# First tile projected ahead of the token product, with its columns loaded first and the energies and logits moved

**Profiler page.** How to read it: one execution, slowest core, us unless ns; L and a number is a source line. 1 busy time by engine, 2 the same in 40 slices (tenths; PEclk the granted TensorE clock), 3 DMA queues, 4 the chain that set the end, 5 groups by cost and what they waited for, 6 DMA issues and landing times.

```text
span 72.0 us, 1842 instructions; the slowest of 8 cores (70.3 to 72.0 us)
## 1 busy us (share of the span) xinstructions
PE 64.9 (90%) x746; PEld 45.6 (63%) x746; DVE 38.1 (53%) x116; ACT 30.2 (42%) x57; POOL 30.3 (42%) x44
## 2 busy tenths in 40 slices
PE   4998499999999999998999999999989899799740
PEld 4992446667578887774879767774554588675410
DVE  2030654997599779872993234520178868300260
ACT  0433072204754836068317175445524506279000
POOL 7100140300820051099999999999800004940000
PEclk9999999999999999999999999999999999999999
DMA  0986998999963000000000000000000000000022
GB/s 9 302 153 69 335 256 169 369 425 407 276 182 55 0 0 0 9 0 0 0 9 0 0 0 9 0 5 0 9 0 0 0 0 0 9 0 0 0 78 72
DMA packets 2810, 5.77 MB, mean 80 GB/s; under 512 B 457, under 2 KB 1233, under 8 KB 2674
## 3 DMA queue, kind: packets, MB, share of 16 engines
q1 hardware_dynamic: 2464, 5.45, 25.3%
q0 software_dynamic: 48, 0.13, 1.3%
q10 hardware_dynamic: 290, 0.07, 0.4%
HBM read 5.38 MB, written 0.27 MB: 79 GB/s over the span
## 4 chain that ended last, share of the span: by engine, by line
PE 76%; DMA 9%; DVE 4%; ACT 3%; issue 3%; SPq 1%; DVEq 0%
PE ps L925 11%; PE ps L918 10%; DMA xT<-in_xcol 9%; PE ps L1012 7%; PE ps L878 5%; PE ps L1017 5%; PE ps L1051 5%; PE ps L1185 4%; PE ps L1231 4%; ACT kphi L503 3%; PE ps L1227 3%; PE ps L1155 2%; PE ps L968 2%; PE ps L1038 2%; DVE res L852 2%
## 5 line engine op out<-in xcount | busy, mean ns | idle before, releaser
L503 ACT ACTIVATE kphi<-ps 128x1024 f32<-128x1024 f32 x8 | 8.2, 1030 | 11.3 <-PE ps L1017 11.3
L371 POOL TENSOR_TENSOR rs<-vw,mhalf 128x2 f32<-128x2 f32 (+1 forms) x5 | 3.8, 751 | 16.4 <-DVE vw L663 16.4
L401 POOL TENSOR_TENSOR ksum<-ksum,kphi 128x1024 f32<-128x1024 f32 x4 | 9.0, 2253 | 0.6
L918 PE MATMUL ps<-wkv,xT 128*128 128x512 f32 x16 | 7.6, 598 | 0.0
L678 DVE SCALAR_TENSOR_TENSOR kvt<-ps,sc,bkv 128x512 f32<-128x512 f32 x8 | 5.8, 746 | 2.3 <-PE ps L925 2.2
L925 PE MATMUL ps<-wkv_parts,x_parts 128*128 128x512 f32 x24 | 6.7, 413 | 0.0
L1012 PE MATMUL ps<-orf,ks 32*128 32x128 f32 x128 | 5.8, 296 | 0.1
L1012 PEld LDWEIGHTS ps<-orf,ks 32*128 32x128 f32 x128 | 4.3, 185 | 2.3 <-issue 1.5
L878 PE MATMUL ps<-xT,tokw 128*128 128x256 f32 x16 | 4.3, 390 | 1.2 <-DMA xT<-in_xcol 1.2
L1017 PE MATMUL ps<-orfw,ksq 32*128 32x128 f32 x128 | 5.1, 273 | 0.0
L859 PE MATMUL ps<-ones 128*128 128x128 f32 x18 | 4.2, 430 | 1.0 <-POOL ones L356 1.0
(11 more groups left out here) (145 smaller groups left out, 123.5 us busy)
## 6 DMA issues: line engine op xcount, KB each, us to landing
restw<-in_rest_w SPq DMA_DIRECT2D x1, 1348.0 KB, 10.9
xT<-in_xcol SPq DMA_DIRECT2D x4, 256.0 KB, 7.9
xh<-in_xrow SPq DMA_DIRECT2D x4, 256.0 KB, 8.2
kvw<-in_kv_w SPq DMA_DIRECT2D x1, 512.0 KB, 3.6
qryw<-in_qry_w SPq DMA_DIRECT2D x1, 384.0 KB, 9.1
outw<-in_out_w SPq DMA_DIRECT2D x1, 384.0 KB, 7.9
out<-res SPq DMA_DIRECT2D x2, 128.0 KB
tokw<-in_tok_w SPq DMA_DIRECT2D x1, 129.5 KB, 3.5
```

The source lines that it names most:

```text
L371: nc.gpsimd.tensor_tensor(rs[:, cols], vw[:, 1, cols], mhalf[:, cols], ALU.pow).then_inc(rstd_ready, 1)
L401: nc.gpsimd.tensor_tensor(ksum[0:r], a, kphi[0:r, slot(g), :, :, 0:P], ALU.add).then_inc(ksum_ready, 2 if before == 1 else 1)
L503: nc.scalar.activation(by_pair, ps[0:r, S_BANK:S_BANK + PPH, 0:KD * P].rearrange("p j (k m) -> p j k m", k=KD), ACT.Exp).then_inc(phi_read ...
L918: ins = nc.tensor.matmul(ps[:, rotation_bank(e), 0:2 * D], halves(xT_chunk(c))[:, k, tile_cols(g)], wkv[:, k, :], start=k == 0, stop=k == ...
```

**Starting point.**

| | before |
|---|---|
| time, median of 3 runs | 74.89 us (74.08 to 75.43) |
| profiled execution: its own time | 74.03 us |
| its span | 72.0 us, slowest of 8 cores (70.3 to 72.0) |
| PE busy | 64.9 us, 90% of the span |
| PE weight load busy | 45.6 us, 63% |
| DVE / ACT / POOL busy | 38.1 / 30.2 / 30.3 us |
| chain that ended last | PE 76%, DMA 9%, DVE 4%, ACT 3% |
| loads | 5.38 MB read |

**Computes.**

```python
h = tanh(x @ W1 + b1); energy = h @ W2 + b2            # token score
weights = softmax(energy over T = 1)
h = concat([x * weights, one_hot(x_txt) @ w], axis=1)  # 1024 image + 32 text rows, D = 256
z = layernorm(h)
q, k, v = split(z @ Wq.T + bq), split(z @ Wk.T + bk), split(z @ Wv.T + bv)   # 16 heads of 16
phi(y) = (exp(y @ orf.T / d_k**0.25 - |y|^2 / (2 sqrt(d_k))) + 1e-6) / sqrt(64)
out = (phi(q) @ (phi(k).T @ v)) / (phi(q) @ sum(phi(k)))
h = h + out @ Wo.T + bo
P = layernorm(h) @ U1;  H = gelu(P @ V1 + b1)
result = h + (H @ U2) @ V2 + b2
```

**Modification.** Four things move, and two warm-up products go. SyncE issues the columns of chunk 0 ahead of the token weights. TensorE projects tile 0 before it forms the token product of chunk 0; the energies of chunks 0 and 1 are formed between the two halves (k = 0 and k = 1) of the projections of tiles 1 and 2; the token product of chunk 2 stands between the turns of tiles 0 and 1. VectorE forms the logits of chunk 1 between the evictions of tiles 0 and 1. `keep_busy` gets 7 products of ones in place of 9. What is computed stays the same. `project` also waits for its columns itself.

```diff
--- before.py
+++ after.py
@@ -330,8 +330,8 @@
                 sp.dma_start(xh[:, chunk_cols(c), :], xrow[:, chunk_cols(c), :]).then_inc(x_in[c], 16)
 
             sp.dma_start(kvw[:], kv_w).then_inc(kv_in, 16)
+            load_cols(0)
             sp.dma_start(tokw[:], tok_w).then_inc(tok_in, 16)
-            load_cols(0)
             load_rows(0)
             load_cols(1)
             load_rows(1)
@@ -722,8 +722,8 @@
             image_statistics(1)
             scaled(0)
             project(("kv", 0))
+            logits(1)
             project(("kv", 1))
-            logits(1)
             weights(1)
             scales(1)
             scaled(1)
@@ -905,7 +905,7 @@
                 else:
                     pe.wait_ge(proj_ready, READY_OF[before])
 
-            def project(g):
+            def project(g, between=None):
                 e, c = ("kv", g), CHUNK_OF[g]
                 bank_free(e)
                 if c >= SPLIT_FROM:
@@ -913,7 +913,10 @@
                     pe.wait_ge(x_lo_ready, c - SPLIT_FROM + 1)
                     project_parts(ps[:, rotation_bank(e), 0:2 * D], g, wkv_parts)
                     return
+                pe.wait_ge(xT_in[c], 16)
                 for k in range(KD):
+                    if k == 1 and between is not None:
+                        energies(between)
                     pe.wait_ge(centred, k + 1)
                     ins = nc.tensor.matmul(ps[:, rotation_bank(e), 0:2 * D], halves(xT_chunk(c))[:, k, tile_cols(g)], wkv[:, k, :],
                                            start=k == 0, stop=k == KD - 1)
@@ -1072,21 +1075,19 @@
                     ins.then_inc(ksum_done, 1)
 
             pe.wait_ge(ones_set, 1)
-            keep_busy(9 * P)
+            keep_busy(7 * P)
             pe.wait_ge(warm_set, 1)
             spread_bias()
             mean_of(wkv_sum, wkv_added, ps[:, MEAN_BANK, 0:2 * D]).then_inc(mean_done, 1)
+            project(0)
             hidden(0)
-            project(0)
-            energies(0)
-            project(1)
+            project(1, between=0)
             hidden(1)
-            project(2)
-            energies(1)
+            project(2, between=1)
             pe.wait_ge(idn_in, 16)
             turn(0)
+            hidden(2)
             turn(1)
-            hidden(2)
             project(3)
             score(0)
             turn(2)
```

**Estimate beforehand.** The prediction took TensorE to bound the kernel from 8.11 to about 56 us. It summed 74.89 - 0.5 (earlier first projection) + 0.1 (later logits) to some 74.45 and predicted 74.4 us, range 73.5 to 75.3.

**Effect.** The kernel now needs 6.7% more time.

| | before | after |
|---|---|---|
| time, median of 5 runs | 74.48 us (74.08 to 75.43) | 82.88 us (79.3 to 84.07) |
| ratio | | 1.067, 95% interval 1.056 to 1.077 |
| profiled execution: its own time, span | 74.03, 72.0 us | 79.45, 77.4 us |
| PE busy | 64.9 us (90%) | 68.2 us (88%) |
| DVE / ACT / POOL busy | 38.1 / 30.2 / 30.3 us | 37.8 / 30.3 / 30.3 us |

The change made the kernel slower by 6.7%, about 5 us. One thing is needed to read the numbers: in some executions two neighbouring cores ran at a mean granted clock near 0.85 and ended some 4 to 9 us after the others, as in three of the five timed runs after the change (the ratio rests on the other two, 79.3 and 79.45 us); ratios and all that follows leave those executions out, and the median of 82.88 us holds them.

What follows compares the result with a forecast made beforehand.

Steps and rivals of the forecast that it cites:

- TensorE bounds the kernel from 8 us on, and a shift at its start carries to the end: From 8.11 to about 56 us TensorE runs almost without a break, so shifting the first product should carry to the end.
- The columns hold the first product, and projecting first gains 0.5 to 0.6 us: At the start, columns landing at 7.98 us hold the token product; projection 0 would start at 7.5 to 7.6, not 8.11.
- their time of 7.7 us: Before the first projection: the first half of the centred weights was expected to be there at about 7.7 us.
- The columns ahead of the token weights come sooner and cost nothing: In the opening loads: columns, spared 129.5 KB and one issue of some 0.4 us, land at about 7.5; no cost charged.
- Two warm-up products fewer bring the mean forward by up to 0.5 us: In TensorE's warm-up: dropping two products of about 0.47 us each lets mean and centring come up to 0.5 us earlier.
- The strongest way to the other side: Before the columns: a longer gap leaves TensorE at 1.2 GHz, adding 1.7 us, about 76.1; slower by over 2%: 0.08.
- The later energies and the logits between the evictions cost 0.1 us: At the first turns: logits some 0.3 us later and second logits between eviction halves, mostly hidden by TensorE; 0.1 us charged.
- the first energies, put at 11.4 us: After projection, product and half a projection: first energies at about 11.4 against 10.93 us, their logits some 0.3 later.

**Why the prediction was wrong.**

The forecast was 0.4 us gained, 74.4 us in a range of 73.5 to 75.3; the kernel became 6.7% slower. The main cause is that TensorE runs out of work before the bias row has landed (the 2 KB bias of keys and values, which the bias product, ahead of the mean, needs) and then does its first real products at the lower of its clock levels. The prediction's sum held no term for either. With the new order of loads and only 7 warm-up products, the warm-up ended at 4.34 us, all its passes at 240 ns, and the row came 0.95 to 2.79 us later. With 14 warm-up products and all else of the change kept, the same kernel lost 1.4% in place of 6.7%.

The loss of core 1 (the slowest after) up to its first score, from the traces before and after, adds up to the 5.66 us by which that score moved:

- The row: the bias product started at 6.80 in place of 5.50 us, 1.30.
- The clock: bias product and mean took 3.76 us together in place of 2.57, 1.19 more. The stretch from the first data product to the first score took 13.41 in place of 11.18 us, while on core 2 after the change, whose projection ran at full rate, it took 11.37; the 2.04 between 13.41 and 11.37 is the clock as well. Together 3.23 us.
- The order of products: 0.94 us of idling between mean and first projection, and 0.19 in that stretch (11.37 against 11.18). Together 1.13.

Point by point:

- *TensorE bounds the kernel from 8 us on, and a shift at its start carries to the end.* Right, in the other direction: 5.66 us at the first score, 5.6 in the span.
- *The columns hold the first product, and projecting first gains 0.5 to 0.6 us.* This step failed: the first data product came 3.43 us later on core 1 (11.50 in place of 8.07) and was held by the centred weights on all eight cores. It read one core's wait of 1.18 us as that of all. Before the change five of eight cores never waited for the columns; their token product followed the mean at once and filled the time in which VectorE centred the weights. With the projection first nothing stands there, and TensorE idled 0.95 us. With the order of products alone changed, the kernel lost 0.8 us (ratio 1.011). The prediction did say that the projection needs the centred weights, but took their time of 7.7 us from the core whose mean was among the earliest.
- *The columns ahead of the token weights come sooner and cost nothing.* The first half held: no core waited for the columns with only the loads reordered. The second failed: that kernel lost 1.9 us (ratio 1.026), since the bias row, loaded through another queue, came later. With 7 warm-up products, where TensorE idles for the row on every core and so shows when it landed, the bias product started at a median of 4.89 us under the old order of loads and 6.20 after the change; with 9 products and the new order of loads it started at 5.84 and 5.86 in two kernels. So the row came 0.95 to 1.3 us later. The 512 KB of weights did not: their sum was started at 4.20 to 5.29 us after the change and 4.34 to 6.11 before. What now goes ahead of the row is 256 KB where 129.5 KB did; at the 184 and 121 GB/s that core 1 moved in the two stretches from 4 to 6 us, the 126.5 KB more are some 0.85 us, an estimate of the right size. That the bytes ahead are the reason was only argued; that the load order is, was measured.
- *Two warm-up products fewer bring the mean forward by up to 0.5 us.* This failed, because the bias product ahead of the mean needs the row: the mean started at 8.64 us on core 1 in place of 7.21. The trace of before had it: three cores waited 0.31, 0.35 and 1.02 us for the row even with 9 products.
- *The strongest way to the other side: a lower clock, one projection at half rate, 1.7 us.* The mechanism was right in that the lower clock came. But the gap was ahead of the bias row and not of the columns, the term stood outside the sum, all outcomes slower by over 2% had a chance of only 0.08 together, and 1.7 us was too little (the clock's part on core 1 was 3.23). It struck the bias product on six cores, the mean on all eight and the whole first projection on four (3.64 to 3.75 us in place of 1.9), and the metric takes the slowest of eight.
- *The later energies and the logits between the evictions cost 0.1 us.* Too low: the stretch from the first data product to the first score took 11.37 to 11.38 us on the four cores that ran it at full rate after the change, and 10.91 to 11.49, at a median of 11.09, before, so some 0.3 us. (The sum 74.89 - 0.5 + 0.1 comes to 74.49 and stood as 74.45, and the first energies, put at 11.4 us, come to some 11.2 by the durations used; neither changes the outcome.)

The Trainium skill, "TensorE: Matmul & The Clock Gate", section "What's actually happening", says that "the default state is throttled, and activity releases the throttle". The traces agree: core 1 went from its 3.36 us warm-up through 2.46 us of idling into passes that took twice as long as at the higher level (3.75 us for the projection in place of 1.96), and with 14 warm-up products no core did. The Trainium skill, "DMA: Bandwidth & Descriptors", section "Queues, rings and completion order", says that a transfer's semaphore write lands only after every earlier write of its DMA engine, across the queues. That would let columns on one queue hold back a row on another; a row 0.95 to 1.3 us later is in line with it, and no run here tells it from a share of bandwidth.

What stays open is, first, which core keeps the low level. The length of the idling does not sort them: after the change core 6 idled 0.95 us and its whole projection took 3.64 us, while cores 3 and 7 idled 1.86 and 1.85 us and theirs took 1.96 and 1.95. Second, the clock's share: 3.23 of 5.66 us on core 1, but 5.2 of the 6.7 points came back with 14 warm-up products. Third, how the 3.4 us of the change with 9 warm-up products divide, since the loads (1.9) and the order of products (0.8) by themselves give 2.7, within the intervals. The kernel with the mean ahead of the bias product, 2.0% over the kernel before, takes the row off the path and keeps the clock up at once, so it confirms the pair and not the shares.

**What to carry to other kernels.**

Read a wait at the start of a kernel on every core before building on it: here the slowest core's 1.18 us for the columns was nothing on five of eight, while the row that ended up ruling was already late on three. A warm-up has to last until its last input is there, not until it usually is; two products saved 0.9 us of a warm-up and, with the row late, cost 2 points of time. A small transfer that heads a dependency chain should be watched when bulk loads are reordered, even on another queue, or the chain should be taken off it, as by forming the mean ahead of the bias product.

**What the runs showed of the hardware.**

- The granted clock in the records misses some low stretches. After the change, core 0 was granted 0.50 from 9 to 14 us and its first projection took 3.75 us; core 1's record says 1.00 from 12 to 14 us and its projection took 3.75 us too. The Trainium skill, "TensorE: Matmul & The Clock Gate", section "Seeing it yourself", says that the clock events in a trace have been "observed to be unreliable"; the durations agree with that.
- TensorE can fall as well as fail to rise. On core 0 after the change the bias product took 1.10 us, the higher level, after 2.79 us of idling, and the mean right behind it took 1.85 us, the lower one, which then lasted to about 15 us, although the engine was busy for nearly all of 11 to 14.
- Moving 256 KB ahead of 129.5 KB on SyncE's queue moved a 2 KB row on ScalarE's queue by 0.95 to 1.3 us at the median core (its product started at 4.89 us against 5.84, 5.86 and 6.20), while the 512 KB ahead of both came no later.
- The warm-up itself ran low. Its 14 passes took 3.35 to 3.36 us on all eight cores after the change, 240 ns each. The 18 passes before the change took 4.21 us on four cores, 234 ns each, and 3.77 to 4.04 on the others; 28 passes took 4.92 to 6.34 us, 176 to 226 ns each, so on every core some of these ran faster.
